# A graph-network kernel with two LSTM layers: three instead of four further steps of each layer fed from on-chip rows

## The chip, the cores and the metric

The kernel runs on one core of a Trainium2 chip. The metric is device time in microseconds (us), the median of a few executions; lower is better. A core has five engines with queues of their own that meet only at semaphores: TensorE (PE; its weight loads are PEld), VectorE (DVE), ScalarE (ACT), GpSimd (POOL) and SyncE (SP, which here only issues transfers). PSUM is TensorE's output memory, in banks; SBUF is the working memory.

## The reference

512 nodes with 128 features. Each node has 33 neighbours, so an LSTM runs over 33 steps (t = 0 to 32) for all nodes at once; two such layers follow each other, and a relational layer with two layer norms ends it. Cut to the part that matters:

```
def _sage_conv(x, src, wih, whh, bih, bhh, wl, bl, wr):     # two times, relu between
    msgs = x[src].reshape(512, 33, 128)                     # one neighbour's row per step
    h = c = 0
    for t in range(33):
        g = msgs[:, t] @ wih.T + h @ whh.T + bih + bhh      # 512 gate values per node
        i, f, gg, o = split(g, 4)
        c = sigmoid(f) * c + sigmoid(i) * tanh(gg)
        h = sigmoid(o) * tanh(c)
    return h @ wl.T + bl + x @ wr.T

x = layernorm(x + sage(relu(sage(x))))
x = layernorm(x + relu(segment_sum((x @ W[type])[src] * norm, dst)))
```

## The kernel before, in words

**Stages.** A short start loads weights and projects all nodes through the input weights, with bias, into a table of 512 rows of 512 gate values (`gate_table`, 2 KB a row, in DRAM, L489, L742, L382). Then come the steps of the first layer, a stage between the layers that makes the second table, the steps of the second layer, and the relational stage (from L1200). In this profile the steps of the first layer run from about 17 to 198 us, those of the second from about 209 to 386 us, and the rest ends at 510 us.

**A step** works on gates turned by 90 degrees: gates lie on partitions, nodes along the row, in two halves h of 256 nodes. PE adds the input's part and the product with h (24 matmuls of 256 columns, L1074, f16 in high and low parts); ACT makes sigmoid and tanh (L517, L529, L533, L509), DVE the products, the cell and the new h (L785, L787, L793, L764), and ACT and DVE split h into high and low part again (L513, L769).

**The input's part comes in two ways.** In most steps (called fetched) POOL issues four indirect transfers (L446), one per 128 nodes, each of 128 rows out of `gate_table` (256 KB); PE turns these rows by transposes into the gates' banks (16 of them, L1067). In the steps of `DIRECT` (1, 3, 8 and 17, called picked here), and in step 0, nothing is fetched: PE picks the nodes' features with a one-hot matrix that DVE built (`build_onehot`, L709, in the second layer used again), 8 matmuls of 512 columns (`gather_x`, L1001), ACT and DVE copy the result out of PSUM (`take_x`, L484 and L703), and 24 matmuls with the input weights take the transposes' place (`gathered_part`, L1009). The bias is then added by ACT in separate instructions for each gate (L523).

**What sets the order of the transfers.** `fetched` (L65) lists the fetched steps of both layers, 28 in each; a step's four transfers are a turn. POOL goes through the turns in order (L436 to L449). The first turn of a layer waits until the table is stored. Five turns have buffers (`DEEP`), so from the sixth on a turn waits until the step that used its buffer has finished its matmuls (L441). And each transfer waits until the one three before it has landed (`IN_FLIGHT` = 3, L443 to L445), so three are under way at most:

```
for k in range(K):
    if turn * K + k >= IN_FLIGHT:
        landed, part = divmod(turn * K + k - IN_FLIGHT, K)
        pool.wait_ge(rows_in[landed % DEEP * K + part], 16 * (landed // DEEP + 1))
    pool.indirect_dma_start(rows[:, j * K + k, :], None, gate_table[l], ...
```

PE waits for a turn's rows at L1102 and for the ACT reads of the banks at L1104 and L1106.

**Beside the steps** lie other pieces, put at fixed step numbers: SP's loads of the second layer's weights, and from the first layer's step 7 on, every second step, one of 12 loads of `code` (1.7 MB in all, L409 and L410, paced by h); in the first layer DVE's conversion of the second layer's weights at step 17 (L831 to L833), with ACT's part at the same step (L554), and the biased copies of x at steps 12 to 16 (L824, L828); in the second layer ACT's `rgcn_hi` at step 8 (L556), DVE's `rgcn_lo` at step 17 (L867), and one-hot matrices for the relational stage, two pieces at each of steps 1, 3 and 8 (L864) and one at each of 16 later fetched steps (L853 to L855).

Of the kernel before, what the change touches and what calls it, by code (L numbers as in the profile page):

```python
# [31 lines left out]
ALU = mybir.AluOpType  # L32
# [8 lines left out]
LO = 32  # L41
WARM = 6

DIRECT = (1, 3, 8, 17)
BY_ONEHOT = (0,) + DIRECT


# [4 lines left out]
def build_program(nc, x, src, rel, turned_x, direct_rows, step_columns, src_cols, rel_cols, dst_cols, norm_cols,  # L52
# [3 lines left out]
    T = E // N  # L56
    NR = rgcn_w.shape[0]
    K = N // P
# [33 lines left out]
    with ExitStack() as ctx:  # L92
# [22 lines left out]
        table_bank = [[gate_bank[2], gate_bank[3], work[:, 2, :], work[:, 3, :]],  # L115
                      [gate_bank[0], gate_bank[1], gate_bank[2], work[:, 2, :]]]

        src_bank = [gate_bank[0], gate_bank[1], work[:, 2, :], work[:, 3, :], work[:, 2, :]]
        sage_bank = [work[:, 2, 0:HN], work[:, 1, 0:HN]]

        x_bank = [gate_bank[3][:, 0:HN], work[:, 3, 0:HN]]
# [42 lines left out]
        x_nodes = sb("x_nodes", [P, K, C], F32)  # L164
# [302 lines left out]
        def _(act):  # L467
# [23 lines left out]
            def take_src(e):  # L491
                act.wait_ge(src_spread, e + 1)
                act.activation(src_direct16[:, e, :], src_bank[e], ACT.Copy).then_inc(src_taken, 1)
# [43 lines left out]
            for l in range(2):  # L537
                for t in range(T):
                    now = l * T + t + 1
                    by_onehot = t in BY_ONEHOT  # L540
                    bias_g, bias_o = ((bias_cols[:, l, gate:gate + 1] for gate in (GATE_G, GATE_O)) if by_onehot
                                      else (0.0, 0.0))
                    if t > 0:
                        high_of_h(1, now - 1)
                        if t + 1 in DIRECT:
                            take_x(l, DIRECT.index(t + 1) + 1)
                    if l == 0 and t in (1, 2):
                        take_src(t + 2)
                    if l == 0 and t == DIRECT[1]:
                        act.wait_ge(lin_loaded, 16)  # L550
                        for a, scale in enumerate((1 / H_SCALE, 1.0) * 2):
                            act.activation(linT[:, a, :], lin_in[:, a, :], ACT.Copy, scale=scale).then_inc(lin_ready, 1)
                    if l == 0 and t == DIRECT[3]:
                        high_of_wih(1)  # L554
                    if l == 1 and t == DIRECT[2]:
                        act.activation(rgcn_hi[:, :], rgcn_sb[:, :, :].rearrange("p r c -> p (r c)"), ACT.Copy,  # L556
                                       scale=W_SCALE).then_inc(rgcn_hi_ready, 1)

                    def i_f(h):
                        if by_onehot:  # L560
                            biased_i_f(l, h, now, (GATE_I, GATE_F) if t > 0 else (GATE_I,))
                        else:
                            gates_i_f(h, now)

                    i_f(0)
                    gate_g(0, now, bias_g)
                    gate_o(0, bias_o)
                    if t == 0:
                        tanh_of_cell(0, now)
                        take_x(l, 1)  # L570
                        high_of_h(0, now)
                        i_f(1)
                        gate_g(1, now, bias_g)
                        gate_o(1, bias_o)
                    else:
                        i_f(1)
                        gate_g(1, now, bias_g)
                        tanh_of_cell(0, now)
                        gate_o(1, bias_o)
                        if t + 1 < T:  # L580
                            high_of_h(0, now)
                    tanh_of_cell(1, now)

                def sage_relu(h):
                    act.wait_ge(sage_done, h + 1)
                    act.activation(h1T[:, h * HN:(h + 1) * HN], sage_bank[h], ACT.Relu,
                                   bias=bl1_col[:, :]).then_inc(h1T_ready, 1)

                if l == 0:
                    act.wait_ge(bl_loaded, 48)  # L590
                    sage_relu(0)
                    sage_relu(1)
                    for h in range(2):
                        act.wait_ge(x_turned, h + 1)
                        high_of_x(slice(2 * h, 2 * h + 2), x_bank[h])
                    act.wait_ge(table_stored, 16 * K)
                    table_part(1, 0)
                    table_part(1, 1)
                    take_x(1, 0)
                    table_part(1, 2)  # L600
                    table_part(1, 3)
# [76 lines left out]
        def _(dve):  # L678
# [98 lines left out]
            def build_picks(blocks):  # L777
                if l == 1:
                    for b in blocks:
                        build_pick(0, b)  # L780
# [24 lines left out]
            def beside_first_layer(t):  # L805

                if t == 4:
                    dve.tensor_copy(node_iota[:, :], node_iota_i[:, :])
                elif t == 5:
                    dve.wait_ge(edges_loaded, 96)  # L810
                    dve.tensor_copy(code_tiles[:, :], src_tiles[:, :]).then_inc(code_computed, 1)
                elif t == 6:
                    dve.tensor_copy(dst_f[:, :], dst_edges[:, :]).then_inc(edge_ready, 1)
                elif t == 7:
                    dve.scalar_tensor_tensor(msg_index[:, :], src_edges[:, :], float(NR), rel_edges[:, :],
                                             op0=ALU.mult, op1=ALU.add).then_inc(edge_ready, 1)
                elif t == 10:
                    high_of_bias(1)
                elif t == 11:
                    low_of_bias(1)  # L820
                elif t == 12:
                    dve.wait_ge(bl_loaded, 48)
                    dve.wait_ge(x_loaded, 16)
                    dve.tensor_scalar(xT_biased[:, :], xT[:, :], bl2_col[:, :], None, op0=ALU.add  # L824
                                      ).then_inc(residual_ready, 1)
                elif 13 <= t < 13 + K:
                    dve.wait_ge(nodes_loaded, 16)
                    dve.tensor_tensor(x_nodes[:, t - 13, :], x_nodes[:, t - 13, :], bl2_rows[:, :], ALU.add  # L828
                                      ).then_inc(residual_ready, 1)
                elif t == 17:  # L830
                    high_of_whh(1)  # L831
                    low_of_whh(1)
                    low_of_wih(1)  # L833
                elif t == 23:
                    dve.tensor_scalar(norm_scaled[:, :], norm_edges[:, 0:PT], 1 / (X_SCALE * W_SCALE), None, op0=ALU.mult
                                      ).then_inc(scales_ready, 1)
                elif 24 <= t < 24 + NR:
                    dve.wait_ge(scales_ready, 1)
                    dve.scalar_tensor_tensor(pick_scale[:, t - 24, :], rel_picked[:, :], float(t - 24), norm_scaled[:, :],
                                             op0=ALU.is_equal, op1=ALU.mult).then_inc(scales_ready, 1)  # L840

            for l in range(2):
# [7 lines left out]
                new_h(1, l * T + 1)  # L850
                for t in range(1, T):
                    now, step = l * T + t + 1, l * (T - 1) + t
                    spare = [s for s in range(DIRECT[2] + 1, T) if s not in DIRECT]  # L853
                    if l == 1 and t in spare[:K * PICK_PIECES[1]]:
                        build_pick(1, spare.index(t))  # L855
                    if l == 0:
# [4 lines left out]
                    if l == 0 and t in DIRECT[:-1]:  # L861
                        build_onehot(DIRECT.index(t) + 2)
                    elif l == 1 and t in DIRECT:
                        build_picks(range(*((6, 8), (8, 10), (10, 12), (12, 12))[DIRECT.index(t)]))  # L864
                        if t == DIRECT[3]:
                            dve.wait_ge(rgcn_hi_ready, 1)
                            dve.scalar_tensor_tensor(rgcn_lo[:, :], rgcn_sb[:, :, :].rearrange("p r c -> p (r c)"), W_SCALE,  # L867
                                                     rgcn_hi[:, :], op0=ALU.mult, op1=ALU.subtract).then_inc(rgcn_lo_ready, 1)
# [107 lines left out]
        def _(pe):  # L976
# [53 lines left out]
            def spread_src(e):  # L1030

                if e in (2, 3):
                    pe.wait_ge(table_taken[e % 2], K // 2)
                if e == 4:
                    pe.wait_ge(src_taken, 3)
                pe.matmul(src_bank[e], row_pick[:, e:e + 1].to_broadcast([XS, P]), src_rows16[:, :], start=True, stop=True
                          ).then_inc(src_spread, 1)

# [21 lines left out]
            for l in range(2):  # L1060
# [26 lines left out]
                for t in range(1, T):  # L1087
# [9 lines left out]
                    else:  # L1097
                        turn = fetched.index((l, t))
                        j = turn % DEEP
                        for h in range(2):  # L1100
# [6 lines left out]
                            input_part(h, 1)  # L1107
                            if h == 0 and t + 1 in DIRECT:
                                gather_x(l, DIRECT.index(t + 1) + 1)
                    if l == 0 and t in (1, 2):  # L1110
                        spread_src(t + 2)
                    if l == 1 and t == 20:
                        pe.wait_ge(residual_ready, 1)
                        pe.matmul(turned_bank[0], ident[:, :], xT_biased[:, 0:HN], start=True, stop=False, skip_group_check=True)
# [215 lines left out]
```

## Time and profile before

| what | us |
|---|---|
| median of 3 runs | 508.66 (505.06 to 510.32) |
| the profiled execution, own time | 512.46 |
| its span, first to last instruction | 510.5 |
| POOL busy | 302.7 (59% of the span) |
| PE busy | 466.1 (91%) |
| mean granted clock of PE | 0.983 of full speed |

The profile is of one execution. Its own time is the span and 1.96 us around it. A step's number of h is read at DVE's `h_full` (L764), which each step writes twice, for the half h = 0 and then for h = 1. A POOL row of L446 is the issue of one transfer (its start and how long POOL was at it, and in brackets how long POOL had stood idle and what by the profile ended that); when the transfer lands is not in that row but is what later rows wait for.

### The profile page before, as it was taken

The page shows a single profiled execution, that of the slowest core. Times are in us where ns is not written, and L with a number is a line of the kernel's source. Part 1 is how long each engine was busy: PE and PEld are TensorE (multiplying, and loading weights), DVE is VectorE, ACT ScalarE, POOL GpSimd, SP SyncE. Part 2 cuts the span into 40 slices and gives each one's busy share as a digit, 9 for nine tenths or more (in the row PEclk, how much of TensorE's full clock was granted, in tenths as well). Part 3 has the DMA queues.
Part 4 walks back from the last instruction along what each step waited for, and adds up shares of the span by engine and source line. Part 5 has one row for each costly group of instructions (what it writes and reads, how often), then busy time and mean ns, then how long its engine had stood idle before and what let it go on. Part 6 is the DMA issues. An engine that isn't in the chain of part 4 may idle for free.

```text
span 510.5 us, 9645 instructions
## 1 busy us (share of the span) xinstructions
PE 466.1 (91%) x3479; PEld 352.5 (69%) x3479; DVE 384.5 (75%) x1040; ACT 358.5 (70%) x896; POOL 302.7 (59%) x312
## 2 busy tenths in 40 slices
PE   9999999998668789999998999977879999999995
PEld 3778888787557666688887788866677545555552
DVE  5688888787556656578888679876577799979864
ACT  4788788787556656678887578776576586777772
POOL 1477666566565670277666776766650777777770
PEclk9999999999999989999999899999899999999998
DMA  3866666756565671366665666665661112211221
GB/s 99 277 179 185 194 180 179 197 157 183 154 185 166 174 190 36 125 185 172 180 168 165 186 182 176 184 167 162 185 166 63 46 48 52 53 52 47 53 51 27
DMA packets 27834, 71.85 MB, mean 141 GB/s; under 512 B 6383, under 2 KB 10405, under 8 KB 27788
## 3 DMA queue, kind: packets, MB, share of 16 engines
q0 software_dynamic: 20416, 63.85, 44.9%
q1 hardware_dynamic: 6284, 6.48, 4.5%
q10 hardware_dynamic: 1088, 0.92, 0.6%
q8 instruction: 28, 0.46, 0.4%
q14 instruction: 18, 0.15, 0.1%
HBM read 68.06 MB, written 3.16 MB: 140 GB/s over the span
## 4 chain that ended last, share of the span: by engine, by line
PE 54%; DMA 18%; POOL 9%; issue 8%; DVE 6%; ACT 5%; DVEq 0%; POOLq 0%; ACTq 0%
DMA rows<-gate_table,src_steps 18%; PE gates L1074 17%; PE work L1250 9%; PE gates L1067 9%; POOL rows L446 8%; PE gates L1009 3%; PE gates L1227 3%; PE work L1001 3%; PE gates L1243 2%; PE work L1243 2%; DVE msg_full L947 2%; ACT act_if L523 1%; PE gates L984 1%; DVE rows L937 1%; PE work L991 1%
## 5 line engine op out<-in xcount | busy, mean ns | idle before, releaser
L446 POOL DMA_INDIRECT rows<-gate_table,src_steps x224 | 223.4, 997 | 153.4 <-DMA rows<-gate_table,src_steps 64.2
L1067 PE MATMUL gates<-ident,rows 128*128 128x128 f32 x896 | 115.3, 276 | 34.8 <-issue 30.6
L1067 PEld LDWEIGHTS gates<-ident,rows 128*128 128x128 f32 x896 | 99.4, 142 | 46.1 <-issue 37.7
L1074 PE MATMUL gates<-h_hi,whh_hi 128*128 128x256 f16 x512 | 129.2, 279 | 0.0
L1074 PE MATMUL gates<-h_hi,whh_lo 128*128 128x256 f16 x512 | 128.9, 278 | 0.0
L461 POOL DMA_INDIRECT edge_rows<-msg_table,msg_index x78 | 77.7, 997 | 40.6 <-issue 19.2
L1074 PE MATMUL gates<-h_lo,whh_hi 128*128 128x256 f16 x512 | 100.3, 278 | 0.2 <-DVE h_lo L769 0.2
L517 ACT ACTIVATE act_if<-gates 128x512 f32<-128x512 f32 x112 | 66.5, 594 | 37.6 <-PE gates L1074 37.6
L785 DVE TENSOR_TENSOR prod_fc<-act_if,cell 128x256 f32<-128x256 f32 x128 | 54.2, 423 | 47.0 <-ACT act_if L517 42.4
L513 ACT ACTIVATE h_hi<-h_full 128x256 f16<-128x256 f32 x128 | 53.4, 417 | 46.5 <-DVE h_full L764 46.5
L769 DVE TENSOR_TENSOR h_lo<-h_full,h_hi 128x256 f16<-128x256 f32 x128 | 54.6, 426 | 31.6 <-ACT h_hi L513 22.6
L1074 PEld LDWEIGHTS gates<-h_hi,whh_hi 128*128 128x128 f16 x512 | 51.0, 100 | 11.9 <-ACT h_hi L513 5.0
L764 DVE SCALAR_TENSOR_TENSOR h_full<-act_o,tanh_c 128x256 f32<-128x256 f32 x132 | 55.4, 420 | 2.9 <-ACT tanh_c L509 2.9
L787 DVE TENSOR_TENSOR prod_ig<-act_if,act_g 128x256 f32<-128x256 f32 x128 | 54.3, 424 | 3.7 <-ACT act_g L529 2.6
L509 ACT ACTIVATE tanh_c<-cell 128x256 f32<-128x256 f32 x132 | 54.7, 415 | 1.7 <-DVE cell L793 1.2
L793 DVE TENSOR_TENSOR cell<-prod_ig,prod_fc 128x256 f32<-128x256 f32 x128 | 54.2, 424 | 2.2
L1074 PEld LDWEIGHTS gates<-h_hi,whh_lo 128*128 128x128 f16 x512 | 51.2, 100 | 6.5
L1074 PEld LDWEIGHTS gates<-h_lo,whh_hi 128*128 128x128 f16 x512 | 48.2, 100 | 10.8 <-DVE h_lo L769 1.0
L529 ACT ACTIVATE act_g<-gates 128x256 f32<-128x256 f32 x112 | 42.8, 382 | 7.5 <-PE gates L1074 2.9
L533 ACT ACTIVATE act_o<-gates 128x256 f32<-128x256 f32 x112 | 42.4, 379 | 0.0
L937 DVE TENSOR_SCALAR rows<-node_iota,dst_f 128x512 f16<-128x512 f16 x132 | 40.0, 369 | 0.0
L1250 PE MATMUL work<-rows,msg_hi 128*128 128x512 f16 x132 | 32.2, 379 | 1.3 <-ACT msg_hi L665 0.9
(158 smaller groups left out, 584.8 us busy)
## 6 DMA issues: line engine op xcount, KB each, us to landing
rows<-gate_table,src_steps POOLq DMA_INDIRECT x224, 3.7
gate_table<-rows SPq DMA_DIRECT2D x8, 256.0 KB, 2.2
edge_rows<-msg_table,msg_index POOLq DMA_INDIRECT x78, 2.5
code<-code_table SPq DMA_DIRECT2D x5, 160.0 KB, 4.0
msg_table<-table_sb SPq DMA_DIRECT2D x4, 192.0 KB, 1.9
code<-code_table SPq DMA_DIRECT2D x5, 128.0 KB, 4.1
whhT<-turned_whh SPq DMA_DIRECT2D x2, 256.0 KB, 3.3
wihT<-turned_wih ACTq DMA_DIRECT2D x1, 256.0 KB, 3.1
```

What stands on the lines that cost most here:

```text
L446: pool.indirect_dma_start(rows[:, j * K + k, :], None, gate_table[l], bass.IndirectOffsetOnAxis(src_steps[:, t, k:k + 1], axis=0)).then_in ...
L461: pool.indirect_dma_start(edge_rows[:, c % 2, n, :], None, msg_rows, bass.IndirectOffsetOnAxis(msg_index[:, pool_first(c) + n:pool_first(c ...
L509: act.activation(tanh_c[:, h, :], cell[:, h, :], ACT.Tanh).then_inc(tanh_ready[h], 1)
L517: act.activation(act_if[:, h, :], gates[:, h, 0, :], ACT.Sigmoid, scale=1 / G_SCALE).then_inc(if_ready[h], 1)
L764: dve.scalar_tensor_tensor(h_full[:, h, :], act_o[:, h, :], H_SCALE, tanh_c[:, h, :], op0=ALU.mult, op1=ALU.mult).then_inc(h_full_ready[h], 1)
L769: dve.tensor_tensor(h_lo[:, h, :], h_full[:, h, :], h_hi[:, h, :], ALU.subtract).then_inc(h_lo_ready[h], 1)
L785: dve.tensor_tensor(prod_fc[:, h, :], act_if[:, h, HN:], cell[:, h, :], ALU.mult)
L787: dve.tensor_tensor(prod_ig[:, h, :], act_if[:, h, 0:HN], act_g[:, h, :], ALU.mult).then_inc(ig_ready[h], 1)
L793: dve.tensor_tensor(cell[:, h, :], prod_ig[:, h, :], prod_fc[:, h, :], ALU.add).then_inc(c_ready[h], 1)
L1067: pe.matmul(gates[:, h, b, q * HN + k * P:q * HN + (k + 1) * P], rows[:, j * K + 2 * h + k, gate * P:(gate + 1) * P], ident[:, :], is_tran ...
L1074: mm = pe.matmul(gates[:, h, b, q * HN:(q + 1) * HN], w[:, gate * P:(gate + 1) * P], state[:, h, :], start=False, stop=last and q == 1, sk ...
L1250: mm = pe.matmul(work[:, 1, :], part[:, k % AHEAD, m, :], dst_onehot[k % AHEAD * GR + m], start=False, stop=False, skip_group_check=True)
```

## The change

`DIRECT` becomes (1, 3, 12): step 12 is picked, steps 8 and 17 are fetched. So each layer has 29 turns in place of 28. The one-hot matrices become four in place of five (with step 0), so the spreading of the source numbers for the fifth one (`spread_src(4)`, `take_src(4)`) and the wait that went with it leave. What hung on steps 8 and 17 moves: the conversion of the second layer's weights goes from step 17 to 12, the biased copies of x from steps 12 to 16 to steps 18 to 22, `rgcn_hi` from step 8 to 3, `rgcn_lo` from 17 to 12, and the three pairs of one-hot pieces lie at steps 1, 3 and 12. The 16 single pieces begin at step 9 as before. `IN_FLIGHT` is 3 before and after.

```
-DIRECT = (1, 3, 8, 17)
+DIRECT = (1, 3, 12)
...
-                    if l == 0 and t in (1, 2):
-                        take_src(t + 2)
+                    if l == 0 and t == 1:
+                        take_src(3)
...
-                    if l == 0 and t == DIRECT[3]:
+                    if l == 0 and t == DIRECT[2]:
                         high_of_wih(1)
-                    if l == 1 and t == DIRECT[2]:
+                    if l == 1 and t == DIRECT[1]:
                         act.activation(rgcn_hi[:, :], rgcn_sb[:, :, :].rearrange("p r c -> p (r c)"), ACT.Copy,
...
-                elif t == 12:
+                elif t == 18:
                     dve.wait_ge(bl_loaded, 48)
...
-                elif 13 <= t < 13 + K:
+                elif 19 <= t < 19 + K:
...
-                elif t == 17:
+                elif t == DIRECT[2]:
                     high_of_whh(1)
                     low_of_whh(1)
                     low_of_wih(1)
...
-                    spare = [s for s in range(DIRECT[2] + 1, T) if s not in DIRECT]
+                    spare = [s for s in range(DIRECT[1] + 6, T) if s not in DIRECT]
...
-                        build_picks(range(*((6, 8), (8, 10), (10, 12), (12, 12))[DIRECT.index(t)]))
-                        if t == DIRECT[3]:
+                        build_picks(range(2 * DIRECT.index(t) + 6, 2 * DIRECT.index(t) + 8))
+                        if t == DIRECT[2]:
...
-                if e == 4:
-                    pe.wait_ge(src_taken, 3)
...
-                    if l == 0 and t in (1, 2):
-                        spread_src(t + 2)
+                    if l == 0 and t == 1:
+                        spread_src(3)
```

## Rows read from the trace of the kernel before

**Rows 1.** The chain that ended last, shares of the span by engine.
```profile
PE 54%; DMA 18%; POOL 9%; issue 8%; DVE 6%; ACT 5%; DVEq 0%; POOLq 0%; ACTq 0%
```

**Rows 2.** POOL's waits, whole run: us in total, times, longest us.
```profile
POOL rows L446 <- DMA rows<-gate_table,src_steps: 64.2, 68, 2.9
POOL rows L446 <- issue: 48.7, 149, 0.7
POOL rows L446 <- PE gates L1074: 5.0, 5, 2.1
```

**Rows 3.** The transfers' line as a group: duration ns of an issue, and landing.
```profile
L446 POOL DMA_INDIRECT rows<-gate_table,src_steps x224: 941/949/1215, 16.7 to 378.2; - x112
...
DMA to landing us min/median/max: 3.2/3.7/6.6
```

**Rows 4.** POOL's timeline, L446: first and last issue of each layer (start, us).
```profile
16.66 1.12 POOL L446 DMA_INDIRECT rows<-gate_table,src_steps  x1 [14.31 <-DMA gate_table<-rows]
...
190.33 0.94 POOL L446 DMA_INDIRECT rows<-gate_table,src_steps  x1 [0.30 <-DMA rows<-gate_table,src_steps]
212.46 0.95 POOL L446 DMA_INDIRECT rows<-gate_table,src_steps  x1 [21.19 <-PE gates L1009]
...
378.25 0.95 POOL L446 DMA_INDIRECT rows<-gate_table,src_steps  x1 [0.30 <-issue]
```

**Rows 5.** The chain in order of time, the first layer's last turn (start, us).
```profile
189.08 4.63 DMA rows<-gate_table,src_steps
...
194.41 1.06 PE gates L1067 x8
195.48 2.62 PE gates L1074 x24
```

**Rows 6.** The same chain, the second layer's end.
```profile
371.00 4.48 DMA rows<-gate_table,src_steps
...
377.24 2.62 PE gates L1074 x24
```

**Rows 7.** DVE's timeline, h_full of half 0: steps 4, 5, 6, 7, 9, 32 (first layer).
```profile
42.15 0.42 DVE L764 SCALAR_TENSOR_TENSOR h_full<-act_o,tanh_c 128x256 f32<-128x256 f32 x1
46.69 0.42 DVE L764 SCALAR_TENSOR_TENSOR h_full<-act_o,tanh_c 128x256 f32<-128x256 f32 x1
51.23 0.42 DVE L764 SCALAR_TENSOR_TENSOR h_full<-act_o,tanh_c 128x256 f32<-128x256 f32 x1
57.32 0.42 DVE L764 SCALAR_TENSOR_TENSOR h_full<-act_o,tanh_c 128x256 f32<-128x256 f32 x1
67.48 0.42 DVE L764 SCALAR_TENSOR_TENSOR h_full<-act_o,tanh_c 128x256 f32<-128x256 f32 x1
...
198.89 0.42 DVE L764 SCALAR_TENSOR_TENSOR h_full<-act_o,tanh_c 128x256 f32<-128x256 f32 x1
```

**Rows 8.** POOL's timeline, L446: first issue of step 10's turn.
```profile
51.34 1.12 POOL L446 DMA_INDIRECT rows<-gate_table,src_steps  x1 [0.44 <-issue]
```

**Rows 9.** POOL's timeline, L446: first issues of the turns of steps 23 and 24.
```profile
127.71 1.16 POOL L446 DMA_INDIRECT rows<-gate_table,src_steps  x1 [0.60 <-PE gates L1074]
...
136.46 0.94 POOL L446 DMA_INDIRECT rows<-gate_table,src_steps  x1 [1.55 <-DMA rows<-gate_table,src_steps]
```

**Rows 10.** First layer, near picked steps: DVE's one-hot build and POOL's issues.
```profile
59.86 1.37 DVE L709 TENSOR_SCALAR src_onehot<-src_direct,block_iota 128x512 f16<-128x512 f16 x4
...
60.17 0.95 POOL L446 DMA_INDIRECT rows<-gate_table,src_steps  x1 [0.30 <-DMA rows<-gate_table,src_steps]
62.90 0.95 POOL L446 DMA_INDIRECT rows<-gate_table,src_steps  x1 [1.78 <-DMA rows<-gate_table,src_steps]
...
103.15 1.19 POOL L446 DMA_INDIRECT rows<-gate_table,src_steps  x1 [2.90 <-DMA rows<-gate_table,src_steps]
```

**Rows 11.** Groups by line: DVE's low part of whh, both layers (busy us, mean ns | idle).
```profile
L698 DVE SCALAR_TENSOR_TENSOR whh_lo<-whhT,whh_hi 128x512 f16<-128x512 f32 x2 | 1.4, 686 | 0.0
```

**Rows 12.** SP's waits: its first load of code.
```profile
SPq L409 <- DVE h_full L764: 13.5, 1, 13.5
```

More of the change, by code:

```diff
@@ L116, in build_program @@
                       [gate_bank[0], gate_bank[1], gate_bank[2], work[:, 2, :]]]
-        src_bank = [gate_bank[0], gate_bank[1], work[:, 2, :], work[:, 3, :], work[:, 2, :]]
+        src_bank = [gate_bank[0], gate_bank[1], work[:, 2, :], work[:, 3, :]]
         sage_bank = [work[:, 2, 0:HN], work[:, 1, 0:HN]]
@@ L825, in beside_first_layer @@
                                       ).then_inc(residual_ready, 1)
-                elif 13 <= t < 13 + K:
+                elif 19 <= t < 19 + K:
                     dve.wait_ge(nodes_loaded, 16)
-                    dve.tensor_tensor(x_nodes[:, t - 13, :], x_nodes[:, t - 13, :], bl2_rows[:, :], ALU.add
+                    dve.tensor_tensor(x_nodes[:, t - 19, :], x_nodes[:, t - 19, :], bl2_rows[:, :], ALU.add
                                       ).then_inc(residual_ready, 1)
-                elif t == 17:
+                elif t == DIRECT[2]:
                     high_of_whh(1)
```

## The prediction

> **What bounds the kernel now.** I read the chain of waits first. PE holds 54% of it, which looks like a kernel bound by matmuls, but DMA and POOL together hold 27% [rows 1], and the transfers of gate rows are the only large stream on either. So the question is whether the two layers of steps end with PE or with that stream. The chain in order of time answers it at both places that count: the last thing before the last matmuls of the first layer is a transfer of rows, 4.63 us from issue to landing, then, 0.70 us later, one half's transposes and the 24 recurrent matmuls [rows 5]. Near the end of the second layer it stands the same way [rows 6]. Both layers end as soon as their last rows have been worked off, and not before.
>
> Then I asked what holds the stream. By POOL's waits, 64.2 us go to landings of earlier transfers (the limit of three under way) and 48.7 us to the 0.3 us or so between issues [rows 2]. Only 5.0 us in five pieces are put down to PE, and I do not believe even those: a buffer is free once the step that used it has done its matmuls, and the reader can check the tightest turn that I found, that of step 10. It needs the buffer of step 4, whose h of half 0 was written at 42.15 us [rows 7] and of half 1 some 1.3 us later; the turn was issued at 51.34 us [rows 8], some 8 us after that. So the buffers never hold the stream: it runs from the first issue of a layer to the last by itself, at a pace of POOL's issue and the landings, whatever PE does.
>
> Its pace: 112 transfers a layer, so 111 distances. First layer (190.33 - 16.66) / 111 = 173.67 / 111 = 1.565 us; second layer (378.25 - 212.46) / 111 = 165.79 / 111 = 1.494 us [rows 4]. The difference of 7.9 us I put down to what else is loaded in the first layer, above all the 12 loads of code, whose number and pacing by steps stay.
>
> Against it stands the pace of a step when rows are there: h of steps 4 to 6 is 4.54 us apart ((51.23 - 42.15) / 2) [rows 7]. A turn of the stream takes 4 x 1.494 = 5.98 us. So fetched steps consume faster than the stream delivers; a picked step consumes nothing, and the stream catches up meanwhile. What does a picked step cost where rows are there? From step 6 to step 9 lies one pick (step 8): 67.48 - 51.23 = 16.25 us, less 3 x 4.54 = 13.62, is 2.63 us [rows 7].
>
> **The change, part by part.**
>
> *One more turn in each layer.* Eight transfers are added. Each lengthens a stream that waits for nobody, and the layer ends a fixed time behind its last issue (first layer: 198.89 - 190.33 = 8.56 us to the h of half 0 [rows 4, 7]). So the price is eight distances. Low end: POOL's fastest issue, 0.941 us, and the 0.30 us behind it, no landing waited for [rows 3, 4]: 1.24 us, 9.9 us for eight. High end: both turns as slow as the slowest turn that I found, from 127.71 to 136.46 us, 8.75 us for four [rows 9]: 17.5 us. I take the second layer's mean, 1.494, for both layers: 8 x 1.494 = 11.95 us. It is the mean of 111 distances where nothing else loads much, and the added turn of the first layer brings no further load of code with it. With the first layer's own mean the sum would be 4 x 1.565 + 4 x 1.494 = 12.2 us, no different.
>
> *One pick less in each layer.* Gone are 8 picking matmuls and two copies; 24 matmuls become 16 transposes; in the first layer one one-hot build of 1.37 us [rows 10] and the spreading of one row of source numbers go too. Without cover all this is the 2.63 us above, in each layer. The cover is the wait for rows: with steps never waiting for them the first layer would reach the h of step 32 at 57.32 + 25 x 4.54 + 2.63 = 173.45 us (57.32 is step 7, with the picking for step 8 already in it) [rows 7]. Now it is at 198.89, with the change by the sum at 204.9. That is 31 us of cover, so I cost the removal at nothing. It only makes PE wait longer for rows: some 5.98 + 2.63 = 8.6 us a layer.
>
> *Where the pick stands (12 for 8 and 17).* A pick lets the stream get ahead; it changes at which steps PE waits. With the stream's times kept, and 4.54 us a step, PE would begin to wait at about step 10, would have rows lying ready after step 12, and would wait again from about step 16 to the end. The end does not depend on it, as the buffers are not full: the turns keep their times, and each one's buffer is freed by the same turn's step, earlier or a few us later than now, against 8 us and more of margin.
>
> *The moved pieces* (conversion of weights to step 12, copies of x to 18 to 22, rgcn_hi to step 3, rgcn_lo to step 12, the pairs of pieces): the longest has the length of the conversion's low part, 0.69 us [rows 11]; each is done once and lies in layers that end with the stream. Nothing, under the same 31 us; without it some 2 us at most, as they are moved and not added. Could one of them wait? SP stood 13.5 us at the first load of code until step 7 was done [rows 12], so all weight loads ahead of it in its queue were issued by about 44 us, and step 12 comes after 75 us. They add no wait. Nothing is moved past POOL's or SP's issues; what is queued behind the added turn on POOL is the later turns, and for these PE waits, which is the price above.
>
> *Sum.* 11.95 us on the profiled execution: span 510.5 to 522.4 us, own time 512.46 to 524.4. That execution lies 3.8 us over the median of the three runs and 2.1 over the slowest of them, so I add the difference to the median: 508.66 + 11.95 = 520.6 us.
>
> **The rivals.**
>
> *A. The steps are the bound after all (faster).* If compute set the end, each pick removed would save 2.63 us: 508.66 - 5.3 = 503.4 us. The point at which this decides: the last issue at 16.66 + 115 p, and 8.56 us on, would have to come before 173.45 us, so p below 1.289 us a transfer. The trace has 1.565 and 1.494; for it speak only PE's 54% of the chain and that POOL's fastest distance, 1.24 us, would do. 0.03.
>
> *B. The picks themselves hold the stream back.* Near picks 8 and 17 of the first layer stand waits of 1.78 and 2.90 us for landings [rows 10]; above the usual 0.30 us that is 1.48 + 2.60 = 4.1 us. If the picks caused them, and step 12 caused none, the change gives 4.1 us back: 508.66 + 11.95 - 4.1 = 516.5 us. Against it: the gather issued right beside the one-hot build took 0.95 us after an idle of 0.30, as quick as any [rows 10], and the loads of code, which start as steps 7, 9 and so on end, explain both places as well. 0.08. The Trainium skill speaks for this rival: SBUF — State Buffer, section "SBUF: two separate sides", says that a fast two-port instruction of VectorE locks GpSimd out of the port by which it writes descriptors, so that its DMA looks stalled. The row of 0.95 us beside four such candidates shows no such stall.
>
> *C. The added turns are dear.* They meet loads of code or land late, at the high end: 508.66 + 17.5 = 526.2 us. For it: single landings reach 6.6 us against a median of 3.7 [rows 3]. Against: the slowest turn [rows 9] lies among the loads of code, and those do not become more. 0.10.
>
> *D. Of the words of the change, "held to three under way" does nothing,* as the limit is three before and after; this has no price and needs no chance.
>
> **How the numbers follow.** The forecast, 520.6 us, has 0.79. Its own range is 508.66 + 9.9 = 518.6 to about 523, and the runs of before scatter from 3.6 us below to 1.7 above their median. The range given runs from 514.5 (the low end less that scatter) to 527.0 (C and a little scatter); it leaves out A and the edges. One per cent, 5.1 us, is about what a measurement of this kernel can tell from no change. The forecast and C lie beyond it (0.89); B at +7.9 us lies beyond it too, but with the scatter I count half of it as the same, and add a little of the forecast's own edge. Slower 0.91, same 0.06, faster 0.03.
>
> **What would show it.** Right: 232 transfers in L446's group; first issue still near 16.7 us; last issue of the first layer near 196 us in place of 190.33; 115 distances between first and last in each layer at 1.47 to 1.60 us; the relational stage as long as now; PE's idle time before L1067 grown by some 15 us in all; no wait of POOL that a buffer explains. Wrong: last issues that stay where they are (the stream has become faster, B or something unseen), a layer whose last step has its rows long before it needs them (A), or turns of over 7 us at step 8 or 17 or at the end (C).

## The result, and the profile after

| | before | changed |
|---|---|---|
| median us | 508.18 (10 runs, 505.06 to 512.31) | 522.29 (10 runs, 517.26 to 526.36) |
| the profiled execution, own time | 512.46 | 518.18 |
| its span | 510.5 | 516.0 |

The ratio is 1.0241, with a 95% interval of 1.019 to 1.0293: of 508.18 us that is 12.2 us more (9.7 to 14.9). The forecast was 11.95 us more. The profiled execution of the changed kernel is one of the quicker ones, 4.1 us under its median, that of before one of the slower ones, so the two profiles differ by 5.5 us of span only. What a profile tells here is where the wait stands; the size comes from the timed runs. Ratios are of undisturbed runs alone, so they can differ from the quotient of two medians, which are of all runs: here that is 1.0278, 14.1 us.

The chain that ended last, by engine, has gained on DMA and issue and lost on PE [rows 1]:

```profile
PE 49%; DMA 23%; issue 11%; POOL 9%; DVE 4%; ACT 3%; DVEq 0%; POOLq 0%; ACTq 0%
```

POOL's waits (total us, times, longest) and the transfers' group are about what they were, with eight transfers more [rows 2, 3]; an issue (shortest 941 ns) and the median landing (3.7 us) are the same:

```profile
POOL rows L446 <- DMA rows<-gate_table,src_steps: 59.1, 72, 3.0
POOL rows L446 <- issue: 52.4, 149, 2.1
...
POOL rows L446 <- PE gates L1072: 7.2, 9, 0.9
```

```profile
L446 POOL DMA_INDIRECT rows<-gate_table,src_steps x232: 941/949/1213, 16.6 to 382.6; - x116
...
DMA to landing us min/median/max: 3.2/3.7/5.9
```

The nine waits put down to PE are no waits for buffers: the tightest turn in the trace, that of step 9, was issued at 50.60 us, 7.6 us after the last h of step 4 (42.99 us), whose buffer it takes.

POOL's timeline, the first and last issue of each layer [rows 4]:

```profile
16.65 1.12 POOL L446 DMA_INDIRECT rows<-gate_table,src_steps  x1 [14.30 <-DMA gate_table<-rows]
...
192.19 0.95 POOL L446 DMA_INDIRECT rows<-gate_table,src_steps  x1 [0.30 <-issue]
212.16 0.95 POOL L446 DMA_INDIRECT rows<-gate_table,src_steps  x1 [19.01 <-DMA gate_table<-rows]
...
382.60 0.95 POOL L446 DMA_INDIRECT rows<-gate_table,src_steps  x1 [0.30 <-issue]
```

115 distances lie between them in each layer: 175.54 / 115 = 1.526 us and 170.44 / 115 = 1.482 us. In this execution the stream was a little faster than in the profile of before (1.565 and 1.494); four distances more, less 0.04 and 0.01 us on each, make the small differences of 1.9 and 4.7 us in the layers' lengths.

The first layer still ends with rows that PE waits for (the chain in order of time, start and us) [rows 5]:

```profile
190.94 3.98 DMA rows<-gate_table,src_steps
...
195.94 1.06 PE gates L1065 x8
197.00 2.62 PE gates L1072 x24
```

And PE's wait ahead of the transposes has grown; on the page of before the same line stood at 34.8 us of idle time, 30.6 of it put down to issue (columns: busy us, mean ns | idle before it):

```profile
L1065 PE MATMUL gates<-ident,rows 128*128 128x128 f32 x928 | 119.9, 276 | 45.3 <-issue 42.9
```

### The profile page after: what moved, and what is told of

The parts are those of the page before. It is cut to its first block, busy times and chain, and to the rows that moved or that the text cites. A ratio compares the mean times of both kernels' runs of the same rounds, so it can differ in the third digit from the quotient of the medians.

```text
span 516.0 us, 9576 instructions
## 1 busy us (share of the span) xinstructions
PE 460.3 (89%) x3446; PEld 349.0 (68%) x3446; DVE 382.9 (74%) x1034; ACT 356.3 (69%) x889; POOL 309.0 (60%) x320
## 4 chain that ended last, share of the span: by engine, by line
PE 49%; DMA 23%; issue 11%; POOL 9%; DVE 4%; ACT 3%; DVEq 0%; POOLq 0%; ACTq 0%
DMA rows<-gate_table,src_steps 22%; PE gates L1072 16%; PE gates L1065 9%; POOL rows L446 9%; PE work L1248 8%; PE gates L1225 3%; PE work L1241 2%; PE gates L1241 2%; PE work L1001 2%; PE gates L1009 2%; DVE msg_full L947 1%; DMA edge_rows<-msg_table,msg_index 1%; PE gates L984 1%; DVE rows L937 1%; PE work L991 1%
## 5 line engine op out<-in xcount | busy, mean ns | idle before, releaser
L446 POOL DMA_INDIRECT rows<-gate_table,src_steps x232 | 229.2, 988 | 152.0 <-DMA rows<-gate_table,src_steps 59.1
L1065 PE MATMUL gates<-ident,rows 128*128 128x128 f32 x928 | 119.9, 276 | 45.3 <-issue 42.9
L1065 PEld LDWEIGHTS gates<-ident,rows 128*128 128x128 f32 x928 | 102.6, 142 | 58.5 <-issue 51.8
L517 ACT ACTIVATE act_if<-gates 128x512 f32<-128x512 f32 x116 | 68.9, 594 | 45.0 <-PE gates L1072 45.0
L529 ACT ACTIVATE act_g<-gates 128x256 f32<-128x256 f32 x116 | 44.4, 383 | 7.2 <-PE gates L1072 2.2
L533 ACT ACTIVATE act_o<-gates 128x256 f32<-128x256 f32 x116 | 43.9, 378 | 0.0
```

The costliest lines, as they stand in the source:

```text
L517: act.activation(act_if[:, h, :], gates[:, h, 0, :], ACT.Sigmoid, scale=1 / G_SCALE).then_inc(if_ready[h], 1)
L1065: pe.matmul(gates[:, h, b, q * HN + k * P:q * HN + (k + 1) * P], rows[:, j * K + 2 * h + k, gate * P:(gate + 1) * P], ident[:, :], is_tran ...
```

## The experiments

The theory: the stream of transfers runs by itself and ends both layers, so a turn costs four distances and a pick costs nothing. The rivals: A, the steps' compute ends the layers; B, picks hold the stream back; C, added turns are dear; and, met on the way, whether it is the limit of three under way that sets the distance. "Distance" below is the mean time from one issue to the next, (last issue - first issue) / (issues - 1) of a layer in the profiled execution.

| run | turns, picks, under way | median us | before, same chip | ratio, 95% interval |
|---|---|---|---|---|
| extra_turn | 29, 4, 3 | 518.88 | 507.01 | 1.0303 (1.0218 to 1.0388) |
| turn_left_out | 28, 3, 3 | 504.49 | 507.01 | 1.0013 (0.9959 to 1.0068) |
| pick27 | 29, 3, 3 | 519.82 | 507.01 | 1.0318 (1.0236 to 1.0399) |
| flight6 | 29, 3, 6 | 471.37 | 507.01 | 0.9342 (0.9272 to 0.9412) |
| before_flight6 | 28, 4, 6 | 470.96 | 506.52 | 0.9303 (0.9264 to 0.9341) |
| flight4 | 29, 3, 4 | 477.92 | 506.52 | 0.9444 (0.9407 to 0.9482) |
| picks6 | 26, 6, 3 | 482.64 | 506.52 | 0.9564 (0.9512 to 0.9615) |
| picks7 | 25, 7, 3 | 487.82 | 506.52 | 0.9644 (0.9602 to 0.9686) |
| code_small | 28, 4, 3 | 506.24 | 508.94 | 0.9915 (0.9838 to 0.9992) |

**One turn more, no pick less (extra_turn).** On the kernel before:

```
-    fetched = [(l, t) for l in range(2) for t in range(1, T) if t not in DIRECT]
+    fetched = [(l, t) for l in range(2) for t in range(1, T) if t not in DIRECT[:3]]
```

> The kernel before with one turn more in each layer: the four transfers of step 17 are issued though step 17 stays picked (its rows are fetched and not used). So 29 turns and four picks. Theory (the layers end with the stream of transfers, one turn costs four distances): about 508.2 + 12 = 520 us, the same as the changed kernel, though no pick was taken away. Rival A (compute ends the layers, a pick removed saves 2.6 us): no change, 508 us. Rival B (picks hold the stream back by up to 4 us): 520 to 524, some 4 above the changed kernel.

Measured 518.88 us, 11.9 over the median of before (by the ratio 3.0%, 2.2 to 3.9). Four transfers in each layer that nobody reads cost as much as the whole change, within the intervals, with all four picks in place. Rival A would have had 508. Between theory and B (some 4 us more) this run alone does not decide.

**One pick less, no turn more (turn_left_out).** On the changed kernel:

```
-    fetched = [... if t not in DIRECT]
+    fetched = [... if t not in DIRECT + (17,)]
...
-                        turn = fetched.index((l, t))
+                        turn = fetched.index((l, t + (t == 17)))
```

> The changed kernel with one turn less in each layer: step 17 transposes step 18's rows, so its input part is not that of step 17, and its own four transfers are left out. So 28 turns and three picks (1, 3, 12). Theory: the time of the kernel before, 508 us (ratio 0.995 to 1.005), though a pick is missing. Rival A: 503 us, 5 under the kernel before. Rival B: 504 us, as the pick's hold is gone and the turns are the same. Rival C (the added turn was dear): 508 too, but then the changed kernel would lie over 520.

Measured 504.49 us, and by the ratio the time of before, 1.0013 (0.9959 to 1.0068). A's 503 would be 0.990 and B's 504 0.992, both below the interval. So the removed pick gave nothing back that can be measured, neither as compute nor as a hold on the stream. Against A this agrees with extra_turn. Against B it is weak: the quotient of the medians, 0.995, lies between B's number and the theory's, and the profiled execution of this run had shorter distances (1.502 and 1.457 us) than that of before.

The trace of the changed kernel says more about B. Of its 4.1 us, 2.60 were the wait of 2.90 us at 103.15 us, beside pick 17 [rows 10]. The changed kernel does not pick step 17, and has such a wait at nearly the same time, at the first transfer for step 18:

```profile
101.25 0.95 POOL L446 DMA_INDIRECT rows<-gate_table,src_steps  x1 [2.87 <-DMA rows<-gate_table,src_steps]
```

The longest wait of all there, 3.01 us, stands at 139.06 us, far from any picked step. The other wait that B counted, 1.78 us near step 8, has no match near 60 us (at most 0.92). So at most some 1.5 us of B's 4.1 are left open.

**The pick elsewhere (pick27).** On the changed kernel, with what hung on step 12 and one matmul that shares a bank moved along:

```
-DIRECT = (1, 3, 12)
+DIRECT = (1, 3, 27)
...
-                elif t == DIRECT[2]:
+                elif t == 27:
...
-                    if l == 1 and t == 20:
+                    if l == 1 and t == 30:
```

> The changed kernel with the third pick at step 27 in place of 12 (the conversion of the second layer's weights goes to step 27 too, one matmul of the second layer from step 20 to 30 as it shares a bank). Theory: the place of a pick does not matter as long as the buffers are not full and the last steps wait for rows again: 520 to 523 us, as the changed kernel. If the place matters (a pick helps the stream only while PE waits, or buffers fill up), some us to either side.

Measured 519.82 us, ratio 1.0318 (1.0236 to 1.0399), which holds the change's 1.0241. The place of the pick does not matter within what the timed runs can tell. In the second layer of this profile the condition of the theory failed, though: the five steps behind the pick followed each other without a wait for rows (22.97 us for five), and the last h of half 0 came 393.10 - 382.36 = 10.7 us behind the last issue, where 8.3 stood in the changed kernel. A pick so near the end leaves the steps no time to use up the lead of the rows.

**Six transfers under way (flight6).** On the changed kernel; the limit of the later stage's transfers stays at three:

```
     IN_FLIGHT = 3
+    GATES_IN_FLIGHT = 6
...
-                    if turn * K + k >= IN_FLIGHT:
-                        landed, part = divmod(turn * K + k - IN_FLIGHT, K)
+                    if turn * K + k >= GATES_IN_FLIGHT:
+                        landed, part = divmod(turn * K + k - GATES_IN_FLIGHT, K)
```

> The changed kernel with up to six gate transfers under way in place of three. If the distance of 1.5 us is set by the limit of three and the landings (59 us of POOL's waits), the waits go and the distance falls toward POOL's own 1.25 us: up to 232 x 0.25 = 58 us less for the stream, then the steps' compute ends the layers, and the time falls to some 470 to 500 us. If the distance is set by what the transfers themselves share (landings grow with their number under way), the distance stays near 1.5 and the time near 520 us.

Measured 471.37 us, 6.6% under the kernel before. POOL's waits, the landings and the first and last issue of each layer:

```profile
POOL rows L447 <- issue: 59.7, 196, 0.3
...
POOL rows L447 <- DMA rows<-gate_table,src_steps: 10.4, 34, 0.3
```

```profile
DMA to landing us min/median/max: 3.4/3.7/5.5
```

```profile
17.02 1.12 POOL L447 DMA_INDIRECT rows<-gate_table,src_steps  x1 [14.68 <-DMA gate_table<-rows]
...
166.59 0.94 POOL L447 DMA_INDIRECT rows<-gate_table,src_steps  x1 [0.30 <-issue]
186.49 0.94 POOL L447 DMA_INDIRECT rows<-gate_table,src_steps  x1 [18.96 <-DMA gate_table<-rows]
...
336.17 0.95 POOL L447 DMA_INDIRECT rows<-gate_table,src_steps  x1 [0.30 <-issue]
```

The waits for landings went from 59.1 to 10.4 us, none of them longer than the 0.3 us that stands between any two issues, and the distance is 149.57 / 115 = 1.301 us and 149.68 / 115 = 1.302 us, little more than POOL's fastest issue and the 0.30 us behind it, 1.24 us. The median landing is 3.7 us as before: twice as many under way did not lengthen it. So some 0.2 us of the distance of 1.5 us were the price of the limit of three. Three issues take at least some 3 x 1.25 = 3.75 us, an estimate from POOL's rows, and that is hardly more than the median landing: in the changed kernel's trace 82 of the 232 transfers took longer than 3.75 us to land (up to 5.9), and with three under way POOL then has to wait for them.

**The same limit on the kernel before (before_flight6).** The same edit on the kernel before.

> The kernel before (four picks, 28 turns) with up to six gate transfers under way. Theory: the change costs 12 us only because the stream ends the layers. With six under way the changed kernel took 471 us and its steps were nearly the bound (rows a few us late at the end). With four picks the stream is 4 x 1.30 = 5.2 us shorter in each layer but the steps 2.6 us longer, so 469 to 472 us: the price of the change is gone. If a turn had a price of its own that does not hang on the stream's pace, about 459 us (12 under 471).

Measured 470.96 us, beside 471.37 for the changed kernel with six. The change's price is gone, as expected. A turn still takes 4 x 1.30 = 5.2 us of the stream, but with four picks the stream no longer ends the layers. The last issue and the last h of the first layer are now 13.65 us apart, where 8.56 stood before [rows 4, 7]:

```profile
159.25 0.95 POOL L447 DMA_INDIRECT rows<-gate_table,src_steps  x1 [0.31 <-issue]
```

```profile
172.90 0.42 DVE L765 SCALAR_TENSOR_TENSOR h_full<-act_o,tanh_c 128x256 f32<-128x256 f32 x1
```

Its last steps follow each other in 4.54 us in both layers, so the steps are the bound here. In flight6 the last issue and the last h lie 8.16 and 8.52 us apart: there the rows still end the layers, by little.

**Four under way (flight4).** The same edit on the changed kernel with 4.

> The changed kernel with up to four gate transfers under way. If the late landings are single ones (median 3.7 us, at most 6.6) that hold all behind them, one more under way already takes most of the waits away: distance 1.30 to 1.38 us and 475 to 495 us. If the wait is for a shared rate, 510 to 520 us.

Measured 477.92 us. Distances 1.349 and 1.309 us. POOL's waits for landings fell from 59.1 to 17.6 us. Four issues take some 5.0 us, by the same estimate, and only 9 of the 232 landings in the changed kernel's trace took longer than that, so one more under way takes most of the wait. Whether late landings come singly, as the expectation had it, is not shown by this.

**Six and seven picks, three under way.** On the changed kernel, the further source numbers being spread one a step, and the second layer's weights converted at step 17 as before:

```
-DIRECT = (1, 3, 12)
+DIRECT = (1, 3, 8, 13, 18, 23)            # picks7: (1, 3, 8, 12, 16, 20, 24)
...
+        pad = sb("pad", [P, 2048], F32)      # picks7: 3072
...
-                    if l == 0 and t == 1:
-                        spread_src(3)
+                    if l == 0 and 1 <= t < XS - 2:
+                        spread_src(t + 2)
...
-                elif t == DIRECT[2]:
+                elif t == 17:
```

> Six picks (1, 3, 8, 13, 18, 23), three transfers under way; a pad keeps the larger one-hot matrices off later buffers. Theory: two turns less than the kernel before in each layer, 16 distances of 1.49, and the steps still faster than the stream: 507 - 24 = 483 us (ratio 0.953). Rival A or a place effect: no gain or slower than 507, as picks cost compute.

> Seven picks (1, 3, 8, 12, 16, 20, 24), three transfers under way. By turns alone 507 - 36 = 471 us. But then the steps' compute is the bound: for the first layer 57.3 + 25 x 4.54 + 5 x 2.63 = 184 us for the last h, 15 less than before, for the second about 10 less, so about 482 us, no better than six picks. 471 would say that a pick's 2.6 us is not paid.

Measured 482.64 us with six and 487.82 with seven. The number for six was met, but not quite for the reason given. PE's longest wait in its steps is no longer for rows (first lines of PE's waits of picks6):

```profile
PE gates L1068 <- ACT act_o L534: 2.2, 10, 0.5
PE work L1251 <- ACT msg_hi L666: 1.5, 2, 0.9
```

and in the first layer the last issue and the last h of half 0 lie 181.08 - 169.96 = 11.1 us apart, where 8.56 stood before [rows 4, 7]:

```profile
169.96 0.95 POOL L447 DMA_INDIRECT rows<-gate_table,src_steps  x1 [0.33 <-DMA rows<-gate_table,src_steps]
```

```profile
181.08 0.42 DVE L765 SCALAR_TENSOR_TENSOR h_full<-act_o,tanh_c 128x256 f32<-128x256 f32 x1
```

So with six picks the steps are already the bound, by some 3 us. By the prediction's own terms they would end at 57.32 + 25 x 4.54 + 3 x 2.63 = 178.7 us, as 57.32 has the picking for step 8 already in it and steps 13, 18 and 23 are left. They took 2.4 us more. Most of that is two things: the h of step 7 came 0.7 us later here (58.06 us), and a pick lengthens its own step too (step 8 took 5.67 us in place of 4.54), which that sum leaves out for step 8. That the stream's 24 us gave the right time is in part luck, as the steps ended the layers. With seven the steps are the bound by far; in picks7 the last h of the first layer stands at

```profile
185.41 0.42 DVE L765 SCALAR_TENSOR_TENSOR h_full<-act_o,tanh_c 128x256 f32<-128x256 f32 x1
```

against 184 expected (that sum has one pick too many in it, step 8 again; with four it is 181.3), and the seventh pick makes the kernel slower by 487.82 - 482.64 = 5.2 us, on average 2.6 in each layer. From the first h of half 0 to the last, the profiles have 3.3 us more in the first layer and 2.3 in the second. That is about rival A's price, 2.63 us, paid as soon as the cover is gone. In part the stream waits for the steps here: POOL's waits put down to PE are 13.4 us in eight pieces, the longest 2.8, where the changed kernel had none over 0.9. The 482 expected of picks7 was too low by 6 us because I took what the steps save in the profile of before (25 us) off the usual median, and that profile's stream was slower than usual: 512.46 - 25 = 487.5. In the profiles the second layer's last h came 386.42 - 361.35 = 25.1 us earlier, as worked out.

**The loads of code cut away (code_small).** On the kernel before:

```
+                    dve.memset(code[:, :], 0.0)
...
-                sp.dma_start(code[:, PE_FIRST[c] * P:PE_FIRST[c + 1] * P],
-                             code_table[...].rearrange("t p -> (t p)").partition_broadcast(P)
+                sp.dma_start(code[0:PE_TILES[c], PE_FIRST[c] * P:(PE_FIRST[c] + 1) * P],
+                             code_table[PE_FIRST[c]:PE_FIRST[c + 1], :]
```

> The kernel before with its 12 loads of code (1.7 MB in the first layer) cut to one 256-byte row for each tile, issued at the same points; the rest of code is set to zero on VectorE at step 4, so the relational stage picks other nodes. If these loads explain the first layer's slower stream (1.565 against 1.494 us), its distance falls to about 1.49 and the time by about 8 us, to 499. If not, the first layer stays at 1.53 to 1.57.

Not clear. The distances were 1.462 us in the first layer and 1.433 in the second, so the first is still slower, by 162.29 - 159.04 = 3.2 us in all in place of 7.9; but the two layers differed by 5.0 us to 9.4 us in the other profiles with three under way and 28 or 29 turns, so one profile settles only that the loads are not all of it. The second layer, in which no code is loaded, was shorter too, 159.04 in place of 165.79 us. The time (499 expected, 506.24 measured) does not help, as the stretch from the last gate transfer to the end became longer, 147.4 us against 132.3: its own indirect transfers took POOL 1167 ns each there, against 997 ns on the page of before:

```profile
L460 POOL DMA_INDIRECT edge_rows<-msg_table,msg_index x78 | 91.1, 1167 | 41.5 <-issue 22.2 <-DMA msg_table<-table_sb 18.0 <-ACT msg_full L655 0.9
```

I do not know why; nothing tried here tells.

## Why the prediction came out as it did

*The stream ends the layers and waits for nobody: shown.* Four unread transfers a layer cost what the change costs (extra_turn), and a pick taken away without a turn gave nothing measurable (turn_left_out). When the stream is made so fast that the steps end the layers of the kernel before, the price of the change is gone (flight6 against before_flight6). That the stream waits for nobody holds with three under way and three or four picks; with seven picks it had waits of 2.8 us for a buffer, and in before_flight6 one of 1.5 us.

*Eight distances, 11.95 us: measured 12.2 (9.7 to 14.9).* The size is right within the interval. That the distance would be the second layer's 1.494 was a choice; the changed kernel's profile had 1.526 and 1.482, extra_turn's 1.526 and 1.444, pick27's 1.535 and 1.461, turn_left_out's 1.502 and 1.457. So the distance is no constant of the kernel, and that the sum came within 0.3 us is partly luck. It probably makes much of the scatter too, which is not shown: with six under way the six runs of flight6 lay within 3.6 us, the changed kernel's ten within 9.1, but pick27's six, with three under way, within 4.6.

*The removal of a pick costs and gives nothing, under 31 us of cover: shown,* and its price without cover, 2.63 us, came back as 2.6 on average when picks7 took the cover away. The cover itself was nearly right: before_flight6 shows a first layer with four picks that hardly waits for rows, 172.90 - 15.06 = 157.84 us from the first h of half 0 to the last. From the first h of the kernel before (17.22 us) that ends at 175.06, where the prediction had 173.45, so the cover was some 30 us. That it was used up with six picks fits too: from 29 turns and 3 picks to 26 and 6, 3 x (5.98 + 2.63) = 25.8 us of a layer's 31 go, and the 5 us that are left are less than the 7.6 us that 103 distances of 1.491 us (picks6) in place of 1.565 take away.

*The place of the picks and the moved pieces: nothing seen in the times* (pick27). The order of waits was as worked out, one step later each time. At steps 10 and 16 the rows came just in time: the h of half 0 stood 8.3 us behind the turn's last issue (68.97 and 60.64 us; 99.50 and 91.18 us), but also only 4.53 and 4.56 us behind the h of the step before. The first steps that got longer were 11 and 17 (6.54 and 6.93 us). At step 13, after the pick, the h stood 12.9 us behind the last issue, so rows lay ready.

*What the profile would show: two sizes missed.* I wrote that the first layer's last issue would stand near 196 us and PE's idle time before the transposes grow by some 15 us. They were 192.19 us and 10.5 us (45.3 against 34.8). Both were worked out with the distances of the profile of before; the profiled execution of the changed kernel had shorter ones. The mechanism holds, the term "distance" was taken as firmer than it is. The range's low end, 514.5 us, should have been 515.0 by its own terms (518.6 - 3.6), which decides nothing.

*The 7.9 us between the layers put down to the loads of code: not shown.* It was no term of the sum. code_small took away part of the difference at most.

*Rivals.* A fell (extra_turn and turn_left_out), but its price is real once the steps are the bound. B fell in the main by the wait of 2.87 us that the changed kernel has where a pick was removed, and narrowly by turn_left_out's interval. The Trainium skill's rule that stood behind it, in SBUF — State Buffer, section "SBUF: two separate sides" (a fast VectorE instruction locks GpSimd out of the port by which it writes descriptors), shows no effect here: with the pick's one-hot build and copy gone the time is that of before, 1.0013. C fell: 1.0241 (up to 1.0293), not 1.035; the intervals of extra_turn and pick27 alone would not exclude it. Turns of over 7 us do stand at step 17 in the first layer (93.67 to 101.25 us) and step 8 in the second (242.22 to 249.94), which I had named as C's sign; but such turns stood elsewhere before, seven of them against five now, so the sign was badly chosen. D was right as far as it went, and it missed what matters most: the limit does not change, but it makes a turn take 6 us in place of 5.2, enough for the stream to end the layers of both kernels by far, and lifting it is worth about three times what the change lost.

## What to carry to other kernels

When the end of a stage hangs on a stream that waits for nothing but itself, price an edit by how many transfers it adds or takes, and cost nothing else until the cover is used up; work out where it is used up, as the other price begins there. Then ask what sets the stream's own distance: if a limit on transfers under way shows as waits for landings while the issue alone would be faster, raise the limit before shifting work between the engines. Here that took 508 us to 471, and three picks or four no longer made a difference.

## What was not expected of the hardware

With three, four and six transfers of 256 KB under way the median landing stayed at 3.7 us, and the distance fell from 1.53 and 1.48 to 1.35 and 1.31 and then to 1.30 us, which is little more than POOL's own issue of 0.95 us and some 0.3 behind it. I had held it possible that the landings grow with six. The Trainium skill, in DMA: Bandwidth & Descriptors, section "Anatomy of one DMA — SWDGE (gpsimd) path", gives a transfer a fixed cost of about 2 us, most of it the wait for its completion; by its formula 256 KB take an estimated 2.6 us. The rows agree roughly: 3.7 us from the start of the issue, 0.95 of it the issue itself. Why some transfers land up to 2 or 3 us later than the median is open.
